# Segment sums over densely sorted edges, with a list of pairs of tile and block

### Which function is being tuned?

```python
# L0: the sum goes by src, rows come from dst, each weighted
messages = edge_val[:, None] * x[edge_col]
agg = jax.ops.segment_sum(messages, edge_row, num_segments=N_NODES)
return jnp.einsum('nd,od->no', agg, W) + b
...
# L1, twice: the sum goes by dst, rows come from src, mean over the edges
msg = x[src]
agg = jax.ops.segment_sum(msg, dst, num_segments=N_NODES)
cnt = jax.ops.segment_sum(jnp.ones((edge_index.shape[1],), x.dtype), dst, num_segments=N_NODES)
agg = agg / jnp.maximum(cnt, 1.0)[:, None]
return agg @ Wl.T + bl + x @ Wr.T
```

### What was edited?

The sort is dense: an edge's place is its rank, blocks follow one another without padding, and 416 tiles hold them. A tile can then belong to several blocks, so the kernel makes a list of 440 (= 416 + 25 - 1) pairs of tile and block on the chip, as four rows: the accumulator's offset, the block's number, the number of gathers that have to be done, and the place in the ring. GpSimd's gathers read the row number right from the loaded records, are unrolled, and fill a ring of 32 tiles; SyncE relays their landing into one count. ScalarE and TensorE load the numbers of a pair into registers, as VectorE did before for the block. ScalarE subtracts the block's first node from the edge's node. Records have three words. One more, unused accumulator block takes surplus pairs. The setup places 200 columns by matmul in place of 192.

```diff
-ET = -(-((EDGES + NB * (P - 1)) // P) // UN) * UN
+PAIRS = EC + NB - 1
+DEEP = 32
+GB = 16
...
-BYPE = 192
+BYPE = 200
...
+                def pair_maps(n, step):
+                    m = edge_map[n - 1]
+                    if step == 0:
+                        dve.wait_ge(s_map, n)
+                        dve.tensor_scalar(m[ACC_AT, :], banks[4][ACC_AT, 0:PAIRS], float(AW), None, ALU.mult)
+                        dve.tensor_copy(m[BLOCK, :], banks[4][BLOCK, 0:PAIRS])
...
-                    dve.tensor_scalar(hot_q[b], iota_row[:, 0:ET], slot_f[:, 0, c:c + 1], None, ALU.is_equal)\
+                    dve.tensor_scalar(hot_q[b], iota_row[:, 0:EC], slot_f[:, 0, c:c + 1], None, ALU.is_equal)\
...
+                def load(eng, row, pair, n, lo, hi):
+                    _, vals = nc.values_load_multi_w_load_instructions(
+                        m[row, ds(pair, n)], engines=(eng,), min_val=lo, max_val=hi)
+                    return vals
...
+                    def relay(first, last):
+                        if first == 0:
+                            for b in range(GB):
+                                sp.wait_ge(s_g[b], 16)
+                                sp.sem_inc(s_done, 1)
+                        with sp.Fori(max(first, 1), last) as t:
+                            for b in range(GB):
+                                sp.wait_ge(s_g[b], t * 16 + 16)
+                                sp.sem_inc(s_done, 1)
...
                 @block.gpsimd
                 def _(pool):
-                    def turn(t):
-                        for b in range(UN):
-                            if b % 4 == 0:
-                                pool.wait_ge(s_fld, t * 2 + (b // 4 + 1))
-                            at_least(pool, s_seg, (t - 1) * UN + (b + 1))
-                            pool.nop(nofuse=True)
-                            pool.indirect_dma_start(G[:, b, 0:D], None, table[:, :],
-                                                    bass.IndirectOffsetOnAxis(idx[:, b // 4, b % 4:b % 4 + 1], 0))\
-                                .then_inc(s_g[b], 16)
-
-                    turn(0)
-                    with pool.Fori(1, ET // UN) as t:
-                        turn(t)
+                    pool.wait_ge(*pool_ready)
+                    for t in range(EC):
+                        if t % (GB // 2) == 0:
+                            at_least(pool, s_done, t - GB // 2)
+                        at_least(pool, s_seg, t - DEEP + NB)
+                        a = t % DEEP * AW
+                        pool.indirect_dma_start(G[:, a:a + D], None, table[:, :],
+                                                bass.IndirectOffsetOnAxis(recs[:, t + 1, 0:1].bitcast(i32), 0))\
+                            .then_inc(s_g[t % GB], 16)
...
                     def one_hot(t, b):
+                        dve.wait_ge(s_wl, t * UN + (b + 1))
                         at_least(dve, s_seg, (t - 1) * UN + (b + 1))
-                        if b % 4 == 0:
-                            dve.wait_ge(s_wl, t * 2 + (b // 4 + 1))
...
                 @block.scalar
                         for h in range(2):
-                            for b in range(4 * h, 4 * h + 4):
-                                at_least(act, s_g[b], t * 16)
-                            r = recs[:, ds(t * UN + 4 * h, 4), :]
-                            act.copy(idx[:, h, :], r[:, :, 0].bitcast(i32)).then_inc(s_fld, 1)
-                            at_least(act, s_hot, (t - 1) * UN + (4 * h + 4))
-                            act.copy(wl[:, 4 * h:4 * h + 4, :], r[:, :, 1:3]).then_inc(s_wl, 1)
+                            tile = load(mybir.EngineType.Activation, GATHERS, t * UN + 4 * h, 4, 1, EC)
+                            blk = load(mybir.EngineType.Activation, BLOCK, t * UN + 4 * h, 4, 0, NB)
+                            for j in range(4):
+                                b = 4 * h + j
+                                at_least(act, s_hot, (t - 1) * UN + (b + 1))
+                                r = recs[:, ds(tile[j], 1), :].rearrange("p a f -> p (a f)")
+                                act.copy(wl[:, b, 0:1], r[:, 1:2])
+                                act.activation(wl[:, b, 1:2], r[:, 2:3], ACT.Identity,
+                                               bias=minus[:, ds(blk[j], 1)]).then_inc(s_wl, 1)
...
                 @block.tensor
-                        for b in range(UN):
-                            pe.wait_ge(s_g[b], t * 16 + 16)
-                            pe.wait_ge(s_hot, t * UN + (b + 1))
-                            at_least(pe, s_acc, (t - 1) * UN + (b + 1))
-                            pe.matmul(banks[b][:, 0:AW], hot[:, b, :], G[:, b, :], start=True, stop=True)\
-                                .then_inc(s_seg, 1)
+                        for h in range(2):
+                            tile = load(mybir.EngineType.PE, GATHERS, t * UN + 4 * h, 4, 1, EC)
+                            at = load(mybir.EngineType.PE, DEEP_AT, t * UN + 4 * h, 4, 0, (DEEP - 1) * AW)
+                            for j in range(4):
+                                b = 4 * h + j
+                                pe.wait_ge(s_hot, t * UN + (b + 1))
+                                at_least(pe, s_acc, (t - 1) * UN + (b + 1))
+                                pe.wait_ge(s_done, tile[j])
+                                pe.matmul(banks[b][:, 0:AW], hot[:, b, :], G[:, ds(at[j], AW)], start=True, stop=True)\
+                                    .then_inc(s_seg, 1)
```

More of the change, by code:

```diff
@@ L104, in gnn_moe_program @@
         tab = [nc.dram_tensor(f"table{i}", (NB * P, D), f32).ap() for i in range(3)]
-        rec_dram = [nc.dram_tensor(f"records{i}", ((ET + 1) * P, 4), f32).ap() for i in range(2)]
+        rec_dram = [nc.dram_tensor(f"records{i}", (EC * P, 3), f32).ap() for i in range(2)]
         xn_dram = [nc.dram_tensor(f"tokens_x{i}", (NB * P, D), f32).ap() for i, m in enumerate(MOE)]
@@ L116, in gnn_moe_program @@
         tri_le = sb(top, "tri_le", [P, P])
-        iota_row = sb(top, "iota_row", [P, ET])
+        iota_row = sb(top, "iota_row", [P, PAIRS])
+        minus = sb(top, "minus", [P, NB + 1])
         iota_col = sb(top, "iota_col", [P, 1])
-        ones = sb(top, "ones", [P, EC])
+        ones = sb(top, "ones", [P, P])
         stats = sb(top, "stats", [P, NB, 2])
         inv_cnt = sb(top, "inv_cnt", [P, NB])
-        edge_map = [sb(top, f"edge_map{i}", [1, ET], i32) for i in range(2)]
+        edge_map = [sb(top, f"edge_map{i}", [P, PAIRS], i32) for i in range(2)]
+        ACC_AT, BLOCK, GATHERS, DEEP_AT = (slice(32 * i, 32 * i + 1) for i in range(4))
         exp_map = [sb(top, f"exp_map{i}", [1, m["NT"]], i32) for i, m in enumerate(MOE)]
@@ L209, in gnn_moe_program @@
             s_sent = [sem(f"s_sent{h}") for h in range(2)]
-            s_cnt, s_tot, s_tcol, s_cum, s_ge, s_map = (sem(n) for n in (
-                "s_cnt", "s_tot", "s_tcol", "s_cum", "s_ge", "s_map"))
+            s_cnt, s_tot, s_tcol, s_cum, s_pcol, s_cum2, s_ge, s_map = (sem(n) for n in (
+                "s_cnt", "s_tot", "s_tcol", "s_cum", "s_pcol", "s_cum2", "s_ge", "s_map"))
             s_hq, s_hr, s_hc, s_placed = (sem(n) for n in ("s_hq", "s_hr", "s_hc", "s_placed"))
@@ L221, in gnn_moe_program @@
             run = sb(ctx, "edge_run", [P, NB])
-            ti = sb(ctx, "edge_ti", [P, NB], i32)
-            tcol = sb(ctx, "edge_tcol", [P, 1])
-            past = sb(ctx, "edge_past", [P, ET])
+            ecol = sb(ctx, "edge_ecol", [P, 1])
+            fcol = sb(ctx, "edge_fcol", [P, 4])
+            icol = sb(ctx, "edge_icol", [P, 4], i32)
+            past = sb(ctx, "edge_past", [P, PAIRS])
+            wide = sb(ctx, "edge_wide", [P, P])
+            split = sb(ctx, "edge_split", [P, PAIRS])
+            pad_slots = sb(ctx, "edge_pads", [P, EC - EREST])[96:P, :]
             CH = EC // 4
@@ L245, in gnn_moe_program @@
             sc = carve(K * EC).rearrange("p (k c) -> p k c", k=K)
-            hot_q = [carve(ET) for _ in range(RING)]
+            hot_q = [carve(EC) for _ in range(RING)]
             hot_c = [carve(2 * P).rearrange("p (i r) -> p i r", i=2) for _ in range(RING)]
             assert taken[0] <= ACC0
-            FILLS = len(rec_dram) + 1
-            TOTALS, FIRST_MAP, EARLY_MAP = 126, 4, 12
+            FILLS = 2
+            TOTALS = 126
             block = ctx.enter_context(nc.Block())
@@ L270, in _ @@
                 sp.wait_ge(s_zero, 1)
-                for r in rec_dram:
-                    sp.dma_start(r.rearrange("(p a) c -> p (a c)", p=P), blank).then_inc(s_fill, 16)
+                sp.dma_start(rec_dram[0].rearrange("(p a) c -> p (a c)", p=P), blank).then_inc(s_fill, 16)
                 sp.dma_start(yt_dram[RECV - 2 * (P - TAIL):RECV, :].rearrange("(p s) d -> p (s d)", s=2),
@@ L308, in _ @@
                 act.copy(rec[0][:, :, 1], ew[:, :]).then_inc(s_copied, 1)
+                act.wait_ge(s_e[0], 48)
+                act.copy(rec[0][:, :, 2], ei[0][:, :]).then_inc(s_copied, 1)
```

(128 more changed lines are left out.)

130 lines of the change are left out of this document (46 added, 84 removed).

### What did one profiled run look like?

The page is one execution under the profiler, slowest core; times in us unless marked ns, Lnnn a source line. Parts: engine busy times, 40 slices in busy tenths (PEclk is TensorE's granted clock), DMA queues, the critical chain, the costliest instruction groups (busy, mean ns, idle before and its releaser), DMA issues. The chain is left out here.

```text
span 3527.1 us, 49553 instructions
## 1 busy us (share of the span) xinstructions
PE 2726.8 (77%) x7754; PEld 1487.7 (42%) x7755; DVE 1754.1 (50%) x4727; ACT 528.2 (15%) x1914; POOL 2145.9 (61%) x2210
## 2 busy tenths in 40 slices
PE   2999788787875999980587787799798887569980
PEld 1444333333364666650233333344333333346650
DVE  8678455555453222214455555432555555543338
ACT  1444100000030222220000000011000000102220
POOL 3777577777676777775577777400677777214430
PEclk9999755666566999995566657699556657559995
DMA  2100133334412111112434443300333334321113
GB/s 66 39 2 2 58 127 125 128 125 138 107 44 75 34 33 34 33 27 75 153 116 129 128 128 116 80 16 18 104 104 105 104 104 129 61 102 63 62 56 108
DMA packets 136908, 287.68 MB, mean 82 GB/s; under 512 B 48929, under 2 KB 79243, under 8 KB 133398
## 3 DMA queue, kind: packets, MB, share of 16 engines
q0 software_dynamic: 95072, 205.14, 20.8%
q1 hardware_dynamic: 35062, 75.17, 5.9%
q10 hardware_dynamic: 6720, 6.77, 0.6%
HBM read 248.34 MB, written 38.58 MB: 81 GB/s over the span
## 5 line engine op out<-in xcount | busy, mean ns | idle before, releaser
L663 PE MATMUL bank<-seg_table_G,seg_table_hot 128*128 128x258 f32 x2640 | 1370.3, 634 | 473.8 <-DMA seg_table_G<-table,seg_table_idx 363.4
L573 POOL DMA_INDIRECT seg_table_G<-table,seg_table_idx x1320 | 1252.8, 949 | 697.3 <-issue 329.9
L663 PEld LDWEIGHTS bank<-seg_table_G,seg_table_hot 128*128 128x128 f32 x2640 | 614.7, 282 | 1229.2 <-DVE wbuf L612 627.9
L605 DVE TENSOR_SCALAR seg_table_hot<-iota_row,seg_table_wl 128x128 f32<-128x128 f32 x1320 | 486.7, 369 | 498.6 <-PE bank L663 347.2
L612 DVE TENSOR_TENSOR wbuf<-wbuf,bank 128x258 f32 x1320 | 559.3, 424 | 280.5 <-PE bank L663 271.1
L193 POOL DMA_INDIRECT records<-rec,pos_dst x416 | 405.5, 975 | 126.8 <-issue 126.8
L999 PE MATMUL bank<-wbuf,ff_hT 128*128 x1408 | 326.4, 381 | 8.0 <-ACT ff_hT L1032 3.5
L343 PE MATMUL bank<-wbuf 128*128 128x440 f32 x768 | 292.8, 543 | 48.9 <-ACT wbuf L317 48.9
L981 PE MATMUL bank<-wbuf,ff_xT 128*128 x704 | 327.9, 601 | 2.4 <-DVE ff_xT L1045 1.5
L193 POOL DMA_INDIRECT records<-wbuf x224 | 254.6, 1137 | 115.5 <-issue 69.2
L648 ACT COPY seg_table_idx<-seg_table_recs 128x4 int32 (+1 forms) x330 | 64.9, 197 | 1591.3 <-DMA seg_table_G<-table,seg_table_idx 1526.8
(11 more groups left out here) (216 smaller groups left out, 1745.9 us busy)
## 6 DMA issues: line engine op xcount, KB each, us to landing
seg_table_G<-table,seg_table_idx POOLq DMA_INDIRECT x1320, 2.7
wbuf<-in_m_w SPq DMA_DIRECT2D x8, 2048.0 KB, 8.7
wbuf<-in_m_w SPq DMA_DIRECT2D x16, 1024.0 KB, 13.8
slots_y<-ff_y SPq DMA_DIRECT2D x56, 128.0 KB, 1.7
records<-rec,pos_dst POOLq DMA_INDIRECT x416, 2.1
table<-wbuf SPq DMA_DIRECT2D x2, 3200.0 KB, 10.9
tokens_x<-wbuf ACTq DMA_DIRECT2D x10, 640.0 KB, 3.3
cb_Y<-tokens_y SPq DMA_DIRECT2D x5, 1280.0 KB, 6.0
```

The lines of the kernel that those rows point to most:

```text
L573: pool.indirect_dma_start(G[:, b, 0:D], None, table[:, :], bass.IndirectOffsetOnAxis(idx[:, b // 4, b % 4:b % 4 + 1], 0))\
L605: dve.tensor_scalar(hot[:, b, :], iota_row[:, 0:P], wl[:, b, 1:2], wl[:, b, 0:1], ALU.is_equal, ALU.mult).then_inc(s_hot, 1)
L663: pe.matmul(banks[b][:, 0:AW], hot[:, b, :], G[:, b, :], start=True, stop=True)\
```

### How fast was the old version?

| | |
|---|---|
| time, median of 3 runs | 3526.41 us (3525.89 to 3528.32) |
| the profiled execution's own time | 3528.89 us |
| span of the profile | 3527.1 us |
| TensorE busy | 2726.8 us (77%) |
| VectorE busy | 1754.1 us (50%) |
| GpSimd busy | 2145.9 us (61%) |
| ScalarE busy | 528.2 us (15%) |
| mean granted TensorE clock | 0.743 |
| first and last gather of the segment sums | 400.1 us and 3028.3 us |

### Did it help?

The edit cost 0.63% of the run time.

The changed kernel takes 3548.3 us (3546.7 to 3551.4, four runs) against 3526.15 us of the kernel before beside it: a ratio of 1.0063, 95% interval 1.0045 to 1.008. It is slower by about 22 us. The profiled spans are 3546.9 and 3527.1 us.

What follows compares the result with a forecast made beforehand. The prediction took GpSimd's gathers to bound each of the three segment sums. From 3526 us it took 90 for fewer gathers and added 10 for register loads: about 3445 us, range 3405 to 3650.

Steps and rivals of the forecast that it cites:

- The step that failed: Segment sums: ScalarE and TensorE, with their new register loads, both stay just under GpSimd, losing some 10 us in all.
- the expert stage: Stage with a register load ahead of each tile; its matmuls idled 2.4 us, so queued products can hide TensorE's loads.
- The first step: Segment sums: GpSimd sets the pace at 1.25 us per gather; 24 fewer gathers save 30 us per sum, 90 over three.
- The setup taken as nothing: Setup: 8 columns move from GpSimd to TensorE, whose moving tile narrows from 440 to 416; counted as nothing.
- The way to the other side: Segment sums: TensorE waits for each gather, loads lie bare, 5.6 us per four pairs, near 3735 us; slower 0.31.
- VectorE's gap: VectorE's load of four numbers leaves a gap of 1.28 us; two such loads were priced at 2.56 us.

### Why was the prediction wrong?

The forecast was 3445 us, faster by 2.3%; measured were 3548.3 us, slower by 0.6%.

**The main cause.** TensorE became the slowest engine of the segment sums through register work in its own instruction stream. It takes 10.38 us for eight pairs of tile and block (a turn of its loop), some 570 us for the 440 pairs of a sum, where GpSimd's gathers allow 8 x 416 x 1.25 / 440 = 9.45 us a turn. Of a turn, 6.2 us go to four checked register loads. This is shown three ways: after the last gather, with GpSimd idle, the pace stays 10.38 us; with the range checks of one of TensorE's two loads left out, the kernel takes 3403.7 us, 0.963 of the kernel before; with the checks left out on ScalarE and VectorE instead, it stays at 3551.4 us.

**The step that failed** is "I expect both to stay just under GpSimd, at a loss of some 10 us in all", both being ScalarE and TensorE with their new register loads. For ScalarE it held: in the run in which TensorE made no use of its loaded numbers, ScalarE kept up a turn of 8.83 us. For TensorE the forecast took the expert stage as its model, where weight loads show 119.5 us of issue and matmuls idle only 2.4. But that stage loads one number ahead of many matmuls. Here two loads of four numbers stand ahead of four products and fill 3.1 us of TensorE's stream, and the matmuls idle 1.7 to 3.0 us ahead of each such four.

**A term was missing from the sum.** The forecast priced the loads and not their use. A wait on a loaded count and an address from a register come with every product. Fixing the address alone brought the turn from 10.38 to 9.54 us and the kernel to 3415.9 us; dropping the wait too brought it to 8.83 us or less. Two loads alone, put into the kernel before, cost only 0.15%. Loads and use together make the loss.

**The first step held, but gained nothing as the kernel stood.** The forecast was that GpSimd at 1.25 us per gather sets the pace and that 24 gathers fewer save 30 us a sum. With one of TensorE's loads unchecked, 416 gathers took 523.4 us in the first sum (1.258 us each) with 5.0 us behind them, against 560.9 and 9.5 us before. In the changed kernel gathers may lead the pairs done by seven, so they slow down to TensorE's 1.29 us; and as there are 440 pairs for 416 gathers, the last gather starts when about 409 pairs are done. The other 31 then cost 31 x 1.30 = 40 us with GpSimd idle, as measured: 40.1, 39.8 and 38.7 us. The tails cost 89.4 us more than before; the gathers' 54.8 us and the 11.7 us by which the first gather came earlier give back 66.5. The ring of 32 could not help, since it was not the gathers that came late.

**The setup taken as nothing** was 11.7 us faster to the first gather, so the term was small but not nothing. The first scatter came 3.8 us earlier (48.98 instead of 52.74 us), and the last of them, eight fewer, started at 352.4 us instead of 375.3; from there to the first gather 36.0 us passed instead of 24.8. What made that stretch longer was not taken apart.

**The way to the other side** that the forecast named was this one: TensorE's loads lying bare. It was sized at 5.6 us per four pairs and 3735 us; measured were 5.19 us per four pairs. That it comes so close is luck in part: it put two loads at 2.56 us, from VectorE's gap, and they fill 3.1 us; it put four products at 4 x 0.70 = 2.8 us, and their register work fills 1.7. Its premise that TensorE would always wait for a gather was not needed: the loads lie bare in the tail too, where every tile has long landed.

The Trainium skill, "Perfetto Trace Analysis", section "Sequencer Loop", says that a sequencer pushes engine instructions into a queue but starts control instructions itself. The trace agrees in kind: loads, checks and the register wait stand on TensorE's instruction stream with 331, 146 + 18 and 51 ns, and while the stream is at two loads (937.8 to 940.9 us) the matmul row runs dry: it ends at 938.41 us and resumes at 941.37, with "issue" as the releaser.

### What carries over to other kernels?

Price a register load with its range checks and with each later use of the register, in the stream of the engine that makes it; here one checked load of four numbers took 1.6 us of the stream, though its records add up to 0.99; an address from a register took 0.10 us per product and a wait on a loaded count about 0.09 us or more. Read such a price from the start of one record to the start of the next, not from the records' lengths. When a change relieves the slowest engine, work out the next one's turn by the same measure, instructions that don't count as busy included: TensorE's matmuls were busy for 5.67 us of a turn of 10.37, and it was still the slowest. And look for a tail behind the last transfer: the pace there tells which engine is slow, with no transfer to blame.

### What did the runs show of the hardware?

- The checks cost more than the load: by their records four times 146 + 18 ns against 331 ns on TensorE, and in the stream 0.28 us for each number. A TENSOR_LOAD of four numbers from SBUF itself took 331 ns on TensorE and 486 ns on ScalarE. The Trainium skill, "DMA: Bandwidth & Descriptors", section "Latency and other measured facts", gives about 600 ns as the floor of a tensor_load; these rows lie below it, and the measurement decides.
- An address from a register cost 0.10 us per product where its record shows 42 ns. Some 60 ns passed between one record of TensorE's stream and the next, which accounts for the other half.
- In the tail four products took 2.0 us in one half of a turn and 3.7 us in the other. With the checks left out on ScalarE and VectorE the long four had changed to the other half, and the halves stayed at 4.97 and 5.41 us: while the instruction stream set the pace, the products' own length did not matter.
- GpSimd's 0.30 us between indirect transfers stayed in the unrolled gathers without the nop (ahead of the last gathers of the first sum, at 924.60 and 925.85 us).
